# GpSimd's splits tied to rows of h in a conditioned residual LSTM

**Profiler page.** The page is one execution under the profiler, slowest core; times in us unless marked ns, Lnnn a source line. Parts: engine busy times, 40 slices in busy tenths (PEclk is TensorE's granted clock), DMA queues, the critical chain, the costliest instruction groups (busy, mean ns, idle before and its releaser), DMA issues.

```text
span 2037.8 us, 146916 instructions
## 1 busy us (share of the span) xinstructions
PE 1993.6 (98%) x59057; PEld 1771.2 (87%) x59057; DVE 1283.8 (63%) x8393; ACT 747.2 (37%) x4239; POOL 623.1 (31%) x1800
## 2 busy tenths in 40 slices
PE   8999999999999999999999999999999999999998
PEld 6888888888888888888888888888888888888887
DVE  6666666666666666666666666666666666666665
ACT  3333333333333333333333333333333333333333
POOL 2332333233333323332332333233333323332332
PEclk9555555555555555555555555555555555555555
DMA  2111011111111111111111111111111110111010
GB/s 95 21 21 27 20 20 25 22 20 21 27 20 20 23 24 20 21 27 20 20 21 27 20 20 26 21 20 21 27 20 20 23 24 20 21 27 20 20 21 20
DMA packets 188304, 48.63 MB, mean 24 GB/s; under 512 B 185468, under 2 KB 187784, under 8 KB 188296
## 3 DMA queue, kind: packets, MB, share of 16 engines
q1 hardware_dynamic: 188024, 48.26, 11.4%
q10 hardware_dynamic: 272, 0.26, 0.0%
HBM read 4.46 MB, written 2.10 MB: 3 GB/s over the span
## 4 chain that ended last, share of the span: by engine, by line
PE 91%; DVE 4%; ACT 2%; issue 2%; DMA 1%; SPq 0%; POOL 0%; POOLq 0%; DVEq 0%
PE psum L386 91%; DVE psum L709 3%; ACT scan_in L785 2%; DMA wx_sb<-in_L_cond_Wx_dram 1%; DVE psum L702 1%; DVE wmax L623 0%; SPq L203 0%; POOL wx_sb L315 0%; DVE xt L602 0%; SPq L205 0%; SPq L198 0%; SPq L199 0%; POOLq L61 0%; PE psum L432 0%; POOL y_cols L308 0%
## 5 line engine op out<-in xcount | busy, mean ns | idle before, releaser
L386 PE MATMUL psum<-h_parts,wh_p 128*128 128x2 f16 (+1 forms) x45056 | 1369.1, 166 | 0.0
L386 PEld LDWEIGHTS psum<-h_parts,wh_p 128*128 128x128 f16 x45056 | 1285.1, 104 | 48.3
L386 PE MATMUL psum<-ring,ident_b 128*128 128x4 bf16 (+2 forms) x12288 | 634.3, 168 | 32.8 <-DVE psum L677 2.6
L386 PEld LDWEIGHTS psum<-ring,ident_b 128*128 128x128 bf16 x12288 | 487.7, 105 | 199.2 <-DVE psum L709 179.3
L782 ACT ACTIVATE sig_f<-psum 128x4 f32<-128x4 f32 x1024 | 178.1, 174 | 1035.4 <-DVE psum L700 1035.4
L700 DVE TENSOR_REDUCE psum<-psum 128x4 f32<-128x8 f32 x1024 | 179.0, 175 | 386.7 <-PE psum L386 386.7
L386 PE MATMUL psum<-x_piece,wx_piece 128*128 128x128 bf16 x1536 | 411.0, 268 | 0.0
L287 POOL CAST ring<-xw 128x64 bf16 (+1 forms) x256 | 121.6, 475 | 906.3 <-POOLq L353 906.1
L712 DVE SCALAR_TENSOR_TENSOR h_parts<-scan_h 128x4 f16<-128x4 f32 x1024 | 174.8, 171 | 247.8 <-ACT scan_h L789 247.8
L787 ACT ACTIVATE scan_h<-psum 128x4 f32<-128x4 f32 x1024 | 180.3, 176 | 141.8
L715 DVE TENSOR_TENSOR_SCAN h_parts<-scan_h,h_parts 128x12 f16<-128x12 f32 x1024 | 188.4, 184 | 35.0
(11 more groups left out here) (93 smaller groups left out, 413.6 us busy)
## 6 DMA issues: line engine op xcount, KB each, us to landing
x_piece<-x_p SPq DMA_DIRECT2D x128, 192.0 KB, 2.7
wx_piece<-wx_p SPq DMA_DIRECT2D x128, 128.0 KB, 2.4
out_dram<-y_rows SPq DMA_DIRECT2D x512, 4.0 KB
x_rows<-in_x_dram SPq DMA_DIRECT2D x4, 512.0 KB, 6.8
wh_sb<-in_L_cond_Wh_dram SPq DMA_DIRECT2D x1, 1024.0 KB, 10.2
wx_sb<-in_L_cond_Wx_dram SPq DMA_DIRECT2D x1, 1024.0 KB, 12.0
w_sb<-in_L_cond_weight_dram ACTq DMA_DIRECT2D x1, 256.0 KB, 2.8
small_rows<-in_cond_dram SPq DMA_DIRECT2D x1, 2.0 KB
```

The source lines that it names most:

```text
L386: return nc.tensor.matmul(out_, lhs, rhs, start=first, stop=last, skip_group_check=True)
```

**Timings so far.**

| what | before |
|---|---|
| median of three runs | 2,039.84 us |
| profiled execution | 2,039.63 us |
| its span in the trace | 2,037.8 us |
| TensorE matmul busy | 1,993.6 us (98%) |
| granted TensorE clock in the loop | 0.5 of full speed |
| VectorE busy | 1,283.8 us (63%) |
| ScalarE busy | 747.2 us (37%) |
| GpSimd busy | 623.1 us (31%) |
| scan of the cell, L709 | 1,024 times, mean 205 ns |
| weight loads' wait for that scan | 179.3 us in all |

**Computes.**

```python
ys = cond / sqrt(256)
d = rsqrt((ys * ys) @ (w * w) + 1e-8)
x = x + ((x * ys[:, None, :]) @ w) * d[:, None, :]

xW = x @ Wx + b
def step(h, c, xw_t):
    a = xw_t + h @ Wh
    i, f, o = sigmoid(a[:, :256]), sigmoid(a[:, 256:512]), sigmoid(a[:, 512:768])
    c = f * c + i * tanh(a[:, 768:])
    h = o * tanh(c)
    return h, c
x = x + hs          # h of every step, h0 = cond, c0 = 0
```

**Change tried.** The wait for a row of h stands at four places of GpSimd's turn instead of one, and `save` comes before the third and fourth operation of the split. SyncE's wait for the split of x asks for one count less.

```diff
-                sp.wait_ge(x_split, i + 2)
+                sp.wait_ge(x_split, i + 1)
...
-            def after_step(step):
+            def calm_after(step):
 
                 pool.wait_ge(h_all, step)
                 pool.sem_inc(pool_seen, 1)
...
                     pool.wait_ge(ring_used, 1)
                     pool.sem_inc(ring_used, -1)
+                    calm_after(done)
                     split_high(half, src)
                     split_rest(half, src)
-                    split_middle(half)
-                    split_low(half)
-                    after_step(done)
+                    calm_after(done + 1)
                     if half == 0:
                         pool.wait_ge(y_turned, i + 1)
                         pool.sem_inc(pool_seen, 1)
                     save(half, t + half * HALF)
+                    split_middle(half)
+                    calm_after(done + 2)
+                    split_low(half)
                     if half == 0:
                         nc.gpsimd.tensor_copy(part[0], now).then_inc(s_pool, 1)
                         settle()
+                        calm_after(done + 3)
                         nc.gpsimd.tensor_tensor(res, now, part[0], ALU.subtract).then_inc(s_pool, 1)
```

**Predicted.** TensorE was taken to set the time, busy 98% of the span at half clock. Per turn 0.11 us saved less 0.02 paid, over 127 turns, gave 11 to 12 us: 2,028 us, range 2,020 to 2,043.

**After the run.** The edit saved 0.74% of the run time.

The kernel after took 2,025.1 us (median of four runs, 2,023.3 to 2,026.33) against 2,040.15 us of the kernel before in the same comparison. The ratio is 0.9926, with a 95% interval from 0.9908 to 0.9943: 15 us or 0.7% faster. Its profiled execution took 2,023.3 us, with a span of 2,021.5 us.

What follows compares the result with a forecast made beforehand.

Steps and rivals of the forecast that it cites:

- Where the loss lay: First half's split: the subtraction on L292 delays VectorE's scan of the cell by 0.11 us a turn, some 14 us.
- Where the subtraction would land: Cast 0.19 us after the row of h; subtraction ends at 1.20 us, holding the scan about 0.01 us in both halves.
- The predicted 0.02 us a turn: GpSimd's subtraction still holding the scan of the cell by about 0.01 us in each half: 0.02 paid a turn.
- The f16 scan: No term for it; the other splits go to steps where the long weight products run, with no size given.
- SyncE's wait: Staging copy still waits for the last projection matmul, later than either count of the split: gives nothing.
- The way to the other side: GpSimd's wait costs 0.30 us, subtraction overlaps scan twice a turn: 0.09 us more per turn, about 2,050 us; slower 0.18.

**Why the prediction came out near, and the step of it that failed.**

The main cause: GpSimd splits the next turn's input terms in two halves, and in the first half's split its subtraction (L292) began 0.10 us ahead of VectorE's scan of the cell and held it, 0.30 us instead of 0.19. TensorE waits for that scan in every step, so 127 turns lost some 14 us. The change moves the subtraction behind the scan's start. The scan's busy time fell from 210.3 to 195.8 us, 14.5 of the 16.3 us by which the profiled span fell. With two idle increments in place of any wait for h, the subtraction also came behind the scan and the kernel took 2,029.22 us, against 2,039.88 of the kernel before beside it. With the change kept but its first wait moved to an earlier signal, the subtraction came 0.08 to 0.09 us ahead in both halves and the kernel took 2,056.34 us.

**Where the loss lay** was predicted rightly: one delay of 0.11 us in a turn, 14 us in all.

**Where the subtraction would land** was wrong, and this is the step that failed. I estimated 0.19 us from the end of the row of h to the first cast (L287), so that the subtraction would begin well ahead of the scan and end just in time, with 0.01 us paid in each half. It was 0.48 us. After the wait two register instructions for the cast's addresses still run, with a median of 132 ns each, and the estimate had put them at nothing. The same wait ahead of the second subtraction (L302), which needs none for its own addresses, was passed in 0.19 us. This is read from GpSimd's queue; no run took the two instructions away. So the subtraction began 0.10 us behind the scan's start, and nothing was paid. The predicted 0.02 us a turn, 2.5 us in all, is most of the 3 us by which the kernel was faster than the forecast of 2,028.

That the time came out near all the same was partly luck. The forecast had the subtraction get out of the scan's way by ending in time; in fact it began behind the scan. Between the two lies a stretch of about 0.21 us ahead of the scan in which a starting subtraction holds it (0.40 us of hold less the scan's own 0.19, an estimate), and the error of 0.29 us was large enough to jump over it. With the first wait moved to the earlier signal the cast began 0.29 us behind the end of the row, the subtraction fell into that stretch, and the kernel took 2,056.34 us.

**The f16 scan** was left out of the sum. The forecast said that the other splits go to steps where the long weight products run, and counted nothing for it. From before to after that is 1.4 us (188.4 to 187.0 us busy). But keeping the second cast off it is also what keeps the gain: with only the new wait ahead of the first cast added to the kernel before, the second cast (L297) began 0.02 us ahead of the f16 scan, that scan's busy time rose to 196.0 us, and the kernel took 2,033.88 us, 9 us more than with the whole change. With the new order of the splits and `save` but without that first wait, the kernel took 2,037.99 us against 2,039.45.

**SyncE's wait** was predicted to give nothing, as the last projection matmul would come later than either count. Alone it gave nothing, 2,039.39 against 2,039.45 us: in the kernel before, the split of x that the larger count asks for ended 2.3 us ahead of SyncE's copy of the projection's operands. In the kernel after, the reordering moves that split to 0.67 us behind the copy's issue, so there the reason given is wrong. The larger count would have put the copies off by at least those 0.67 us, and the second of them lands only some 0.3 us ahead of its first use. The smaller count may thus guard the gain; no run shows what leaving it out of the kernel after would cost.

**The way to the other side** was named rightly and sized too small. I said that a wait of 0.30 us would make the subtraction overlap the scan twice a turn, and took 0.09 us more per turn, 2,050 us. The 0.11 us of one delay would have made 2,054. The kernel whose cast began 0.29 us behind the row took 2,056.34: a delay was 0.13 us there. It did not come true for the change because its cast began 0.48 us behind the row. Between those two, 0.19 us on an engine that is idle for 70% of the span, lie 31 us.

The Trainium skill states in "SBUF — State Buffer", section "SBUF: two separate sides", that a VectorE operation with two SBUF inputs and a GpSimd operation that reads SBUF lock the same pair of ports, the first to start keeping it for its whole instruction. The order of the starts decides in this case's traces too: a scan that began 0.03 us before the subtraction took 0.19 us, one that began 0.10 us after it took 0.30. The whole instruction is not what the measurement shows: a cast that lasts 0.47 us let the scan end 0.27 us after the cast's start, and a scan that takes 0.19 us by itself ended only 0.05 us behind the end of the subtraction that held it. There the measurement decides.

What stays open: the ports were not measured themselves. The runs show which operations hold which scan and from when; that it is a lock on ports is the page's explanation. Open too is what SyncE's smaller count is worth in the new order.

**What to carry to other kernels.**

Where a chain of short VectorE operations sets the pace, look at every GpSimd operation that reads SBUF and ask which scan or two-input operation begins just after it. One such collision a turn cost 0.7% here, and GpSimd's share of busy time shows nothing of it; the mean of a scan beside its undisturbed length does (205 against 191 ns). A wait that shifts one GpSimd operation shifts all that follow it, so check each against both scans, and against what other engines wait for: here the last split of x moved past the issue of a copy. And read what the queue still does between a wait and its operation: register instructions count.

**What the runs showed of the hardware.**

How long a GpSimd operation holds a scan that starts behind it depends on the operation, and is counted from the operation's start. From the timelines, the end of the scan less the start of the GpSimd operation:

| GpSimd operation, its length | scan starts later by | scan ends after the GpSimd start | scan lasts |
|---|---|---|---|
| subtraction L292, 0.35 us (before) | 0.10 | 0.40 | 0.30 |
| subtraction L292, 0.34 us (after, first wait moved to an earlier signal) | 0.09 | 0.39 | 0.30 |
| copy in its place, 0.24 us | 0.01 | 0.28 | 0.27 |
| copy in its place, 0.24 us | 0.11 | 0.30 | 0.19 (free) |
| cast L297, 0.47 us (before, with the first wait added) | 0.02 | 0.27 | 0.25 |

So the copy and the cast are alike at 0.27 to 0.28 us, although the cast lasts twice as long, and only a scan that follows them by less than about 0.09 us is delayed (an estimate: 0.28 less the free scan's 0.19). For the subtraction the dangerous stretch is about 0.21 us (0.40 less 0.19). One theory was that the operand count decides whether an operation holds at all. It does not: one input in SBUF is enough.

The other way round the cost is small. A subtraction that began 0.03 us behind a scan took 0.36 us instead of 0.35 (before), a cast that began 0.02 us behind the f16 scan 0.49 instead of 0.47 (before, with the first wait added).

Two increments of a semaphore that nobody waits for, put ahead of the first cast of one half, made the kernel before 11 us faster.
